# Reciprocal square roots by Newton steps on VectorE, and their inputs squared by ScalarE, in a transformer block

## The chip, the cores and the metric

The kernel runs on one core of a Trainium2 chip. The metric is the device time of one execution in microseconds, as the median of three runs. The engines are named as the profile names them: PE is TensorE, DVE VectorE, ACT ScalarE, POOL GpSimd, SP SyncE, which issues the DMAs. Each engine works through its own instructions in order, and the engines meet by semaphores.

## The reference

For each of 8 batches of 512 tokens of 128 features: a layer norm with modulation, an attention of 16 heads of 64, a second layer norm with modulation, and a mixture of 16 experts with a router. What matters here are the places with a reciprocal square root:

```
m = jnp.mean(x, axis=axis, keepdims=True)
v = jnp.var(x, axis=axis, keepdims=True)
return (x - m) / jnp.sqrt(v + eps)                  # layer norm, twice in a batch

var = jnp.mean(jnp.square(x), axis=-1, keepdims=True)
return x * jax.lax.rsqrt(var + eps) * w             # RMS norm of the attention's input

norm = jnp.linalg.norm(x, axis=-1, keepdims=True)   # of each head of q and of k
normed = x / jnp.maximum(norm, 1e-12)
scale = (gamma + 1.0) * DIM_HEAD ** 0.5
return normed * scale[None, :, None, :]
...
sim = jnp.tanh(sim / SOFTCLAMP) * SOFTCLAMP         # soft clamp ahead of the softmax
```

## The kernel before, in words

Nothing but the input and the output goes through DRAM. The work is a pipeline written out by hand in slots. A slot is one head of one batch, `slot(b, h)`, so there are 128 slots with attention in them; batch -1 is the start-up, and the last slots finish the last batch's feed-forward part. Every engine has its own `slot(b, h)` (POOL L433, ACT L524, PE L660, DVE L952), and these set the order of the work on each engine. Slots of batches 2 to 5 are a loop in the program, the others are written out.

In slot h of batch b the engines work on different things at once. The scores of head h+1 are multiplied (PE, L640 and L641, into the banks S0 and S1), clamped by tanh and exponentiated (ACT, L513 and L522, into the two halves of `pr`). POOL rounds the exponentials of head h to 16 bits (`ph`, L457), DVE takes the rest (`pl = pr - ph`, L1015), and PE multiplies `ph` and `pl` of head h-1 with the values V (L655 to L657, into bank O). DVE divides the sum out (L1026 and L1028, tile `O_sb`), and in odd slots PE transposes two heads of it into bank M7, from which ACT copies `OT` (L582).

Beside it the q and k of a later group of heads are made. Four slots together (one tile of 128 tokens in each, `GH` = 4) make the q and k of four heads. In each slot: PE projects q and k into bank M6 (L617), ACT copies all 512 columns to `qk` (L540), POOL squares them (`sq`, L446) and weighs the k half with `gam` (L450), DVE sums the squares of each head (`ss`, L986); PE then projects V into the same bank M6, and ACT and DVE take it from there (L562 and L997). In batch -1 and 0 ACT squares from PSUM instead of POOL (L545). Once in four slots, after slots 0, 4, 8 and 12, DVE clamps the 32 sums of a token (`nx`, L1096) and POOL raises them to the power -0.5 (`hn`, L497, in `powers`). In slots 0 and 4 four more columns ride along, the variances of the next batch's layer norm and RMS norm. Later POOL multiplies `qk` with `hn` (L476) and splits the product into two 16-bit parts (L481 and L485), which a DMA transposes.

The layer norm ahead of the feed-forward part has its own power (L500, in slot 3), and DVE applies it and the first one to the tokens (`standardize`, L935). Slots 7 to 15 carry the feed-forward part of the batch before: bank M7 goes round between gate and up products of half the tokens (PE), tanh (ACT, L599), two multiplications (DVE, L1043 and L1049), the same for the other half, the spread weights of the experts (PE, L816) and their product (DVE, L1011, `hj`), and in odd slots the transposes to `OT`. In slots 6 and 7 DVE does the routing in many small instructions.

A word on `settled()` in the code: a DVE instruction that reads what the one ahead of it wrote waits on DVE's own semaphore for it.

## Time and profile before

| what | value |
|---|---|
| median of three runs | 1425.99 us (1424.76 to 1426.65) |
| the profiled execution | 1424.32 us, of which the span is 1422.2 us |
| granted TensorE clock, mean | 0.867 of full |
| PE busy | 1033.3 us, 73% |
| DVE busy | 943.4 us, 66% |
| ACT busy | 734.5 us, 52% |
| POOL busy | 1233.5 us, 87% |

The share of busy time is a mean over the span. Of the 40 slices of the span, POOL is busy for 90% or more in 33, and the last three show next to nothing of it: there only the last feed-forward part is left. A busy time may hold time in which an instruction had started and stood, and a busy PE is not PE at its peak.

### The profile page before, as it was taken

The page shows a single profiled execution, that of the slowest core. Times are in us where ns is not written, and L with a number is a line of the kernel's source. Part 1 is how long each engine was busy: PE and PEld are TensorE (multiplying, and loading weights), DVE is VectorE, ACT ScalarE, POOL GpSimd, SP SyncE. Part 2 cuts the span into 40 slices and gives each one's busy share as a digit, 9 for nine tenths or more (in the row PEclk, how much of TensorE's full clock was granted, in tenths as well). Part 3 has the DMA queues.
Part 4 walks back from the last instruction along what each step waited for, and adds up shares of the span by engine and source line. Part 5 has one row for each costly group of instructions (what it writes and reads, how often), then busy time and mean ns, then how long its engine had stood idle before and what let it go on. Part 6 is the DMA issues. An engine that isn't in the chain of part 4 may idle for free. (4 is left out here: it accounts for less than half of the span.)

```text
span 1422.2 us, 26739 instructions
## 1 busy us (share of the span) xinstructions
PE 1033.3 (73%) x9638; PEld 711.7 (50%) x9638; DVE 943.4 (66%) x1623; ACT 734.5 (52%) x1044; POOL 1233.5 (87%) x817
## 2 busy tenths in 40 slices
PE   3566656778876778777778688776977578787867
PEld 2334444556544555545545455444654456555544
DVE  4655556676766765866677766767766666577646
ACT  1356664655535564645555555455654455645621
POOL 3999999999989999999999999999998999998210
PEclk9978898888987897968899788978888789988988
DMA  4223232212221121312114121212212112123000
GB/s 165 45 60 45 45 46 38 60 31 38 45 60 38 38 45 25 68 38 42 34 30 84 23 45 38 58 42 45 38 30 53 38 38 46 31 64 47 10 16 8
DMA packets 154815, 63.70 MB, mean 45 GB/s; under 512 B 137280, under 2 KB 149568, under 8 KB 154560
## 3 DMA queue, kind: packets, MB, share of 16 engines
q1 hardware_dynamic: 154688, 61.98, 21.8%
q8 instruction: 84, 1.38, 0.4%
q14 instruction: 43, 0.35, 0.1%
HBM read 9.52 MB, written 2.10 MB: 8 GB/s over the span
## 5 line engine op out<-in xcount | busy, mean ns | idle before, releaser
L1015 DVE TENSOR_TENSOR pl<-pr,ph 128x2048 f16<-128x2048 f32 x128 | 351.7, 2748 | 43.3 <-POOL ph L457 43.3
L457 POOL TENSOR_SCALAR ph<-pr 128x2048 f16<-128x2048 f32 x128 | 244.8, 1913 | 53.9 <-ACT pr L522 53.8
L513 ACT ACTIVATE pr<-S 128x1024 f32<-128x1024 f32 x256 | 260.9, 1022 | 9.7 <-DVE pl L1015 9.2
L522 ACT ACTIVATE pr<-pr 128x1024 f32<-128x1024 f32 x256 | 262.8, 1056 | 0.0
L655 PE MATMUL O<-Vh,ph 128*128 128x65 f16 x2048 | 226.3, 204 | 22.3 <-DVE O_sb L1028 22.3
L640 PE MATMUL S<-QK 128*128 128x512 f16 x512 | 220.6, 431 | 15.0 <-issue 10.8
L497 POOL TENSOR_TENSOR hn<-nx,half 128x32 f32<-128x32 f32 (+2 forms) x34 | 219.0, 6441 | 11.5 <-DVEq L1101 11.4
L656 PE MATMUL O<-Vl,ph 128*128 128x64 f16 x2048 | 225.7, 202 | 0.0
L657 PE MATMUL O<-Vh,pl 128*128 128x65 f16 x2048 | 225.7, 203 | 0.0
L655 PEld LDWEIGHTS O<-Vh,ph 128*128 128x128 f16 x2048 | 201.7, 104 | 28.2 <-DVE pl L1015 24.9
L641 PE MATMUL S<-QK,KS 128*128 128x512 f16 x512 | 215.3, 421 | 0.0
L656 PEld LDWEIGHTS O<-Vl,ph 128*128 128x128 f16 x2048 | 202.6, 105 | 5.2 <-issue 2.5
L481 POOL TENSOR_SCALAR qks<-qk 128x512 f16<-128x512 f32 x128 | 179.6, 1403 | 27.0 <-POOL qk L476 21.4
L657 PEld LDWEIGHTS O<-Vh,pl 128*128 128x128 f16 x2048 | 202.3, 104 | 0.0
L540 ACT ACTIVATE qk<-M 128x512 f32<-128x512 f32 x116 | 69.3, 598 | 242.4 <-PE M L619 242.4
L986 DVE TENSOR_REDUCE ss<-sq 128x8 f32<-128x512 f32 x128 | 87.1, 681 | 149.8 <-POOL sq L446 136.8
L485 POOL TENSOR_TENSOR qks<-qk,qks 128x512 f16<-128x512 f32 x128 | 158.3, 1236 | 10.7
L476 POOL TENSOR_TENSOR qk<-qk,hn 128x512 f32<-128x512 f32 x128 | 151.6, 1184 | 0.0
L450 POOL TENSOR_TENSOR qk<-qk,gam 128x256 f32<-128x256 f32 x128 | 126.7, 989 | 16.1 <-ACT sq L545 8.2
L446 POOL TENSOR_TENSOR sq<-qk 128x512 f32<-128x512 f32 x101 | 131.7, 1304 | 3.1 <-ACT qk L540 3.1
L997 DVE SCALAR_TENSOR_TENSOR Vl<-M,rV,Vh 128x256 f16<-128x256 f32 x120 | 57.5, 479 | 78.6 <-ACT Vh L562 77.2
L582 ACT ACTIVATE OT<-M 128x512 f32<-128x512 f32 x64 | 38.2, 598 | 136.5 <-PE M L626 136.5
(194 smaller groups left out, 2177.3 us busy)
## 6 DMA issues: line engine op xcount, KB each, us to landing
KS<-QK SPq DMA_DIRECT2D x64, 256.0 KB, 3.7
x_in<-in_x SPq DMA_DIRECT2D x8, 256.0 KB, 3.1
QK<-qks SPq DMA_TRANSPOSE x128, 3.1
x<-in_x SPq DMA_DIRECT2D x8, 256.0 KB, 3.3
out<-hb SPq DMA_DIRECT2D x8, 256.0 KB, 2.4
pr<-in_wqkv SPq DMA_DIRECT2D x1, 1536.0 KB, 8.9
OT<-in_wg SPq DMA_DIRECT2D x1, 576.0 KB, 11.5
OT<-in_wu SPq DMA_DIRECT2D x1, 576.0 KB, 12.4
```

What stands on the lines that cost most here:

```text
L457: nc.gpsimd.tensor_scalar(ph[:, h % 2].rearrange("p a q -> p (a q)"), pr[:, h % 2].rearrange("p a q -> p (a q)"), 1.0, 0.0, ALU.mult, ALU. ...
L481: nc.gpsimd.tensor_scalar(qks[:, (h + 7) % 2, :, 0, :], qk[:, par, t].rearrange("p r (h d) -> p (r h) d", d=DH), 1.0, 0.0, ALU.mult, ALU.a ...
L485: nc.gpsimd.tensor_tensor(qks[:, (h + 7) % 2, :, 1, :], qk[:, par, t].rearrange("p r (h d) -> p (r h) d", d=DH), qks[:, (h + 7) % 2, :, 0, ...
L497: nc.gpsimd.tensor_tensor(hn[:, cols], nx[:, cols], half[:, cols], ALU.pow).then_inc(hn_rdy, 1)
L513: nc.scalar.activation(pr[:, k, 2 * u:2 * u + 2, :], S[u][:], ACT.Tanh, scale=QSCALE * QSCALE / SOFTCLAMP).then_inc(tanh_d, 1)
L522: nc.scalar.activation(half, half, ACT.Exp, scale=SOFTCLAMP * DH ** -0.5).then_inc(exp_d, 1)
L640: mm(S[u][:, a, :], QK[:, r // GH, 1, r % GH, ks], QK[:, r // GH, 0, r % GH, :], start=True, stop=False)
L641: last = mm(S[u][:, a, :], KS[:, r, ks], QK[:, r // GH, 0, r % GH, :], start=False, stop=True)
L655: mm(o, ph[:, k % 2, t, qs], Vh[:, t, k, :], start=(t == 0), stop=False)
L656: mm(o[:, 0:DH], ph[:, k % 2, t, qs], Vl[:, t, k, :], start=False, stop=False)
L657: last = mm(o, pl[:, k % 2, t, qs], Vh[:, t, k, :], start=False, stop=(t == NT - 1))
L1015: V.tensor_tensor(pl[:, h % 2], pr[:, h % 2], ph[:, h % 2], ALU.subtract).then_inc(plo_rdy, 1)
```

## The change

The powers leave POOL. A function `newton` on DVE makes the reciprocal square root of a group in ten instructions (a shift, a subtraction from a constant, and three Newton steps of which the last instruction stands apart), each waiting for the one before. The operands lie in unused columns of bank O (`n1x`, `n1t`, `floor`, `n1m`) or, for the second layer norm, of bank ACC (`n2x`, `n2t`, `n2m`), with one tile in SBUF (`ny`). `inverse_roots` calls it once in four slots, between the reciprocal and the multiplication that give `O_sb`. The second norm's steps are spread over slot 3. ACT now applies the norms to the tokens (Identity with scale and bias), squares for the RMS norm, and makes the small copies `modA`, `modC` and `rV`. ACT squares q and k from bank M6 in every batch and copies the q half alone; DVE multiplies the k half by `gam` out of bank M6 (`kg_d`). The projection of V, and in the start-up the next one of q and k, wait for that multiplication where they waited for ACT's copy. In the start-up q and k are projected into bank M6 and no longer into O.

```diff
-                    if live(b, h, 11):
...
-                            nc.gpsimd.tensor_tensor(sq[:], qk[:, par, t].rearrange("p r n -> p (r n)"),
-                                                    qk[:, par, t].rearrange("p r n -> p (r n)"),
-                                                    ALU.mult).then_inc(sq_d, 1)
-                            pool.wait_ge(sq_d, a + 1 - SQUARES_ACT)
-                        nc.gpsimd.tensor_tensor(qk[:, par, t, 1], qk[:, par, t, 1], gam[:, GW * g:GW * g + GW],
-                                                ALU.mult).then_inc(kg_d, 1)
...
-                def powers(b, h):
...
-                        nc.gpsimd.tensor_tensor(hn[:, cols], nx[:, cols], half[:, cols], ALU.pow).then_inc(hn_rdy, 1)
...
+                        act.wait_ge(nb1_rdy, b + 2)
+                        for t in range(NT):
+                            nc.scalar.activation(xh[:, t, :], x_in[:, t, :], ACT.Identity, scale=hn[:, 0, NW + t:NW + t + 1],
+                                                 bias=nb1[:, t:t + 1]).then_inc(xh_rdy, 1)
...
-                        nc.scalar.activation(qk[:, par, i].rearrange("p r n -> p (r n)"), proj_banks(b)[0][:],
-                                             ACT.Copy).then_inc(qk_ev, 1)
-                        if isinstance(b, int) and a < SQUARES_ACT:
-                            if a:
-                                act.wait_ge(ss_rdy, a)
-                            nc.scalar.activation(sq[:], proj_banks(b)[0][:], ACT.Square).then_inc(sqa_d, 1)
+                        nc.scalar.activation(qk[:, par, i, 0], proj_banks(b)[0][:, 0:GW], ACT.Copy).then_inc(qk_ev, 1)
+                        if not isinstance(b, int) or a:
+                            act.wait_ge(ss_rdy, a)
+                        nc.scalar.activation(sq[:], proj_banks(b)[0][:], ACT.Square).then_inc(sqa_d, 1)
...
                         elif live(b, h, 12):
-                            pe.wait_ge(qk_ev, s + 13)
...
+                            pe.wait_ge(kg_d, s + 13)
...
+                def newton(X, T, Y, steps):
+
+                    for k in steps:
+                        v = settled()
+                        if k == 0:
+                            done(v.tensor_single_scalar(T.bitcast(I32), X.bitcast(I32), 1, ALU.arith_shift_right))
+                        elif k == 1:
+                            done(v.tensor_scalar(Y.bitcast(I32), T.bitcast(I32), -1.0, MAGIC, ALU.mult, ALU.add))
+                        elif k % 3 == 2:
+                            done(v.tensor_tensor(T, Y, X, ALU.mult))
+                        elif k % 3 == 0:
+                            done(v.scalar_tensor_tensor(T, T, -0.5, Y, ALU.mult, ALU.mult))
+                        else:
+                            done(v.scalar_tensor_tensor(Y, T, 1.5, Y, ALU.add, ALU.mult))
+
+                def inverse_roots(b, h):
...
+                    if norms:
+                        dve.wait_ge(ss_rdy, HEADS * b + h + 8 + GH)
+                        done(settled().tensor_tensor(n1x[:, 0:NW].rearrange("p (t n) -> p t n", n=2 * GH), ss[:, par],
+                                                     floor.rearrange("p (t n) -> p t n", n=2 * GH), ALU.max))
+                    newton(X, T, Y, range(10))
+                    if live(b, h, 3):
+                        dve.wait_ge(qn_d, HEADS * b + h + 4)
+                    settled().scalar_tensor_tensor(hn[:, par, cols], T, 1.5, Y, ALU.add, ALU.mult).then_inc(hn_rdy, 1)
...
+                    if live(b, h, 12):
...
+                        dve.wait_ge(sqa_d, a + 1)
...
+                        V.tensor_tensor(qk[:, par, i, 1], proj_banks(b)[0][:, GW:2 * GW], gam[:, GW * g:GW * g + GW],
+                                        ALU.mult).then_inc(kg_d, 1)
...
+                            moments(x1)
+                            done(settled().tensor_scalar(n2m, mv[:, :, 0], -1.0, None, ALU.mult))
+                            done(settled().tensor_scalar(n2x, mv[:, :, 1], LN_EPS, None, ALU.add))
+                        newton(n2x, n2t, ny[:, 0:NT], ((), (0, 1), (2, 3), (4,), (5, 6), (7, 8), (), (9,))[p])
```

POOL, in the loop over batches, at the end of a slot 8 and in the next slot, before; `sq`, `gam` and `hn` are as above, and `REGISTER_ALU` is the counting of a wait:

```order
L485 TENSOR_TENSOR qks<-qk,qks 128x8x64
L370 REGISTER_ALU
L497 TENSOR_TENSOR hn<-nx,half 128x32
L370 REGISTER_ALU
L446 TENSOR_TENSOR sq<-qk 128x512
L449 REGISTER_ALU
L450 TENSOR_TENSOR qk<-qk,gam 128x256
L370 ISA
L457 TENSOR_SCALAR ph<-pr 128x2048
```

The same place on POOL in the change (L437 is the rounding to `ph`, L466 the second part of the split):

```order
L466 TENSOR_TENSOR qks<-qk,qks 128x8x64
L367 ISA
L437 TENSOR_SCALAR ph<-pr 128x2048
L454 REGISTER_ALU
L457 TENSOR_TENSOR qk<-qk,hn 128x512
```

Three instructions between two roundings are gone. DVE, slot 8 in the loop, from `pl` to the first multiplication of the next slot, before:

```order
L1015 TENSOR_TENSOR pl<-pr,ph 128x2048
L1026 RECIPROCAL rd<-O 128x4
L908 REGISTER_ALU
L1028 TENSOR_TENSOR O_sb<-O,rd 128x4x64
L1040 REGISTER_ALU
L1043 SCALAR_TENSOR_TENSOR xh<-xh,M 128x256
```

The same place on DVE in the change; of the ten steps of `newton` the first stands here (L929), and nine more of the same shape follow where the dots are:

```order
L1054 TENSOR_TENSOR pl<-pr,ph 128x2048
L1065 RECIPROCAL rd<-O 128x4
L949 TENSOR_SCALAR O<-ms 128x32
L906 REGISTER_ALU
L960 TENSOR_TENSOR O<-ss,O 128x32
L906 REGISTER_ALU
L929 TENSOR_SCALAR O<-O 128x32
...
L965 SCALAR_TENSOR_TENSOR hn<-O,ny 128x32
L1067 TENSOR_TENSOR O_sb<-O,rd 128x4x64
L1079 REGISTER_ALU
L1082 SCALAR_TENSOR_TENSOR xh<-xh,M 128x256
```

Thirteen instructions, each waiting for the one before, now stand between the reciprocal and `O_sb`, and ahead of the next slot's feed-forward multiplication. In every slot, DVE's sum of squares is now followed by the k half; the rows of the change in the same slot:

```order
L1015 TENSOR_REDUCE ss<-sq 128x8
L1023 REGISTER_ALU
L1026 TENSOR_TENSOR qk<-M,gam 128x256
L1079 REGISTER_ALU
L1082 SCALAR_TENSOR_TENSOR xh<-xh,M 128x256
```

Before, the rows L986 and L1043 stood there with the clamp L1096 between them in slot 8 alone.

## Rows read from the trace of the kernel before

**Rows 1.** The page's busy times of the engines, with shares of the span:

```profile
PE 1033.3 (73%) x9638; PEld 711.7 (50%) x9638; DVE 943.4 (66%) x1623; ACT 734.5 (52%) x1044; POOL 1233.5 (87%) x817
```

**Rows 2.** The page's groups: busy us, mean ns, then idle before and releaser:

```profile
L497 POOL TENSOR_TENSOR hn<-nx,half 128x32 f32<-128x32 f32 (+2 forms) x34 | 219.0, 6441 | 11.5 <-DVEq L1101 11.4
...
L450 POOL TENSOR_TENSOR qk<-qk,gam 128x256 f32<-128x256 f32 x128 | 126.7, 989 | 16.1 <-ACT sq L545 8.2
L446 POOL TENSOR_TENSOR sq<-qk 128x512 f32<-128x512 f32 x101 | 131.7, 1304 | 3.1 <-ACT qk L540 3.1
```

**Rows 3.** POOL's timeline across two slots: start us, us, engine, line, instruction:

```profile
685.72 1.89 POOL L457 TENSOR_SCALAR ph<-pr 128x2048 f16<-128x2048 f32 x1
...
699.99 1.90 POOL L457 TENSOR_SCALAR ph<-pr 128x2048 f16<-128x2048 f32 x1
...
708.91 1.90 POOL L457 TENSOR_SCALAR ph<-pr 128x2048 f16<-128x2048 f32 x1 [0.32 <-ACT pr L522]
```

**Rows 4.** POOL's, then DVE's timeline in one slot of batch 0:

```profile
138.16 1.90 POOL L457 TENSOR_SCALAR ph<-pr 128x2048 f16<-128x2048 f32 x1
...
141.16 2.54 POOL L481 TENSOR_SCALAR qks<-qk 128x512 f16<-128x512 f32 x1
...
144.89 0.73 POOL L450 TENSOR_TENSOR qk<-qk,gam 128x256 f32<-128x256 f32 x1
145.59 1.90 POOL L457 TENSOR_SCALAR ph<-pr 128x2048 f16<-128x2048 f32 x1
...
140.09 3.12 DVE L1015 TENSOR_TENSOR pl<-pr,ph 128x2048 f16<-128x2048 f32 x1 [0.37 <-POOL ph L457]
```

**Rows 5.** Two lines of DVE: shortest, median and longest duration of their instructions:

```profile
L1015 DVE TENSOR_TENSOR pl<-pr,ph x128: 2274/2879/3302, 81.3 to 1361.1; 128x2048 f16<-128x2048 f32 x128
...
L1096 DVE TENSOR_TENSOR nx<-ss,clamp x32: 191/216/1817, 38.2 to 1273.8; 128x32 f32<-128x32 f32 x32
```

**Rows 6.** DVE's timeline of small dependent instructions with operands in PSUM:

```profile
638.60 0.23 DVE L1248 TENSOR_REDUCE ACC<-ACC 128x4 f32<-128x64 f32 x1
638.86 0.17 DVE L1249 TENSOR_SCALAR ACC<-ACC 128x4 f32<-128x4 f32 x1
```

**Rows 7.** Groups by line and shape: busy us, mean ns, then idle before:

```profile
L986 DVE TENSOR_REDUCE ss<-sq 128x8 f32<-128x512 f32 x128 | 87.1, 681 | 149.8 <-POOL sq L446 136.8 <-issue 8.1 <-ACT sq L545 4.7
...
L997 DVE SCALAR_TENSOR_TENSOR Vl<-M,rV,Vh 128x256 f16<-128x256 f32 x120 | 57.5, 479 | 78.6 <-ACT Vh L562 77.2 <-issue 1.1
...
L1028 DVE TENSOR_TENSOR O_sb<-O,rd 128x256 f32<-128x256 f32 x128 | 54.3, 425 | 4.4
...
L935 DVE TENSOR_SCALAR xh<-x,mv,hn 128x128 f32<-128x128 f32 x32 | 34.3, 1132 | 14.6 <-POOL hn L500 14.6
...
L935 DVE TENSOR_SCALAR xh<-x_in,mv,hn 128x128 f32<-128x128 f32 x32 | 27.6, 895 | 0.0
...
L1096 DVE TENSOR_TENSOR nx<-ss,clamp 128x32 f32<-128x32 f32 x32 | 23.3, 729 | 4.5 <-DVE ss L986 3.9
...
L545 ACT ACTIVATE sq<-M 128x512 f32<-128x512 f32 x15 | 9.0, 599 | 39.7 <-DVE ss L986 39.7
```

**Rows 8.** POOL's, then DVE's timeline late in the last batch:

```profile
1312.61 1.90 POOL L457 TENSOR_SCALAR ph<-pr 128x2048 f16<-128x2048 f32 x1 [3.48 <-ACT pr L522]
...
1356.96 1.90 POOL L457 TENSOR_SCALAR ph<-pr 128x2048 f16<-128x2048 f32 x1 [4.53 <-ACT pr L522]
...
1337.01 0.42 DVE L1043 SCALAR_TENSOR_TENSOR xh<-xh,M 128x256 f32<-128x256 f32 x1 [1.50 <-ACT xh L599]
```

**Rows 9.** Stretches: length, busy us of PE, PEld, DVE, ACT, POOL, then granted clock:

```profile
79.37:224.36 144.99, 91.21 (x1036) 64.65 (x1037) 83.09 (x102) 91.70 (x125) 140.10 (x88) 0.84 0.30 47
727.49:803.46 75.97, 58.78 (x530) 38.35 (x531) 52.68 (x90) 38.83 (x54) 70.82 (x47) 0.81 0.23 48
803.46:894.73 91.27, 69.31 (x687) 50.58 (x682) 64.52 (x112) 51.10 (x75) 85.33 (x57) 0.88 0.21 41
1229.43:1282.44 53.01, 38.94 (x358) 25.06 (x356) 32.22 (x45) 25.51 (x34) 51.84 (x32) 0.84 0.28 58
```

More of the change, by code:

```diff
@@ L112, in block_kernel @@
         aux = sb("aux", [P, SEQ])
[L113 to L114 removed]
+        hn = sb("hn", [P, 2, NW + NT])
+        ny = sb("ny", [P, NW + NT])
+        nb1, nb2, rs2 = sb("nb1", [P, NT]), sb("nb2", [P, NT]), sb("rs2", [P, NT])
         rV = sb("rV", [P, NT])
[L116 to L119 removed]
+        ms = sb("ms", [P, NT])
         ss = sb("ss", [P, 2, NT, 2 * GH])
@@ L176, in quiet @@
             return ACC[:, at:at + n].rearrange("p (t e) -> p t e", e=shape[1])
-        n2x, n2t = ACC[:, 0:NT], ACC[:, NT:2 * NT]
+        n2x, n2t, n2m = (ACC[:, NT * i:NT * (i + 1)] for i in range(3))
+        AT = NT * (DH + 1) + 4
+        n1x, n1t, floor, n1m = (O[:, AT + at:AT + at + n] for at, n in
+                                ((0, NW + NT), (NW + NT, NW + NT), (2 * (NW + NT), NW), (3 * NW + 2 * NT, NT)))
         sco_p, scb_p, gs_p, eq_p = quiet(0, NT, E), quiet(64, NT, E), quiet(128, NT, NG), quiet(144, NT * NG, NG)
@@ L487, in slot @@
                                                 qks[:, (h + 7) % 2, :, 0, :], ALU.subtract).then_inc(qlo_rdy, 1)
-                    powers(b, h)
-                def powers(b, h):
-                    norms = h % GH == 0 and live(b, h, 8)
-                    tokens = h in (0, 4) and batch(b + 1)
-                    if norms or tokens:
-                        cols = slice(0 if norms else NW, NW + NT if tokens else NW)
-                        hold(pool, nx_rdy, GROUPS * b + GROUPS + h // GH + 1)
-                        nc.gpsimd.tensor_tensor(hn[:, cols], nx[:, cols], half[:, cols], ALU.pow).then_inc(hn_rdy, 1)
-                    if h == 3 and batch(b - 1):
-                        pool.wait_ge(n2_rdy, b)
-                        nc.gpsimd.tensor_tensor(hn[:, NW + NT:], nx[:, NW + NT:], half[:, NW + NT:],
-                                                ALU.pow).then_inc(n2_pow, 1)
                 run(pool, slot)
@@ new lines, in inverse_roots @@
+                def inverse_roots(b, h):
+                    norms = h % GH == 0 and live(b, h, 8)
+                    tokens = h in (0, 4) and batch(b + 1)
+                    if not norms and not tokens:
+                        return
+                    par = ((h + 8) // GH) % 2
+                    cols = slice(0 if norms else NW, NW + NT if tokens else NW)
+                    X, T, Y = n1x[:, cols], n1t[:, cols], ny[:, cols]
+                    if h == 8:
+                        done(V.tensor_scalar(floor.rearrange("p (t n) -> p t n", n=2 * GH),
+                                             ms[:].unsqueeze(2).to_broadcast((P, NT, 2 * GH)),
+                                             NORM_MIN * NORM_MIN, None, ALU.mult))
+                    if tokens and h == 0:
+                        settled()
+                        done(V.tensor_scalar(n1x[:, NW:], mv[:, :, 1], LN_EPS, None, ALU.add))
+                        done(V.tensor_scalar(n1m, mv[:, :, 0], -1.0, None, ALU.mult))
+                    if tokens and h == 4:
+                        done(V.tensor_copy(n1x[:, NW:], ms[:]))
+                    if norms:
[6 more added lines that the diff above has]
+                    settled().scalar_tensor_tensor(hn[:, par, cols], T, 1.5, Y, ALU.add, ALU.mult).then_inc(hn_rdy, 1)
+                    if tokens and h == 0:
+                        hold(dve, hn_rdy, GROUPS * b + GROUPS + 1)
+                        V.tensor_tensor(nb1[:], hn[:, par, NW:], n1m, ALU.mult).then_inc(nb1_rdy, 1)
```

146 lines of the change are left out of this document (60 added, 86 removed).

## The prediction

> **What bounds the kernel now.** I read four views: the busy times, the costliest groups, POOL's and DVE's timelines over some slots, and the stretches of a batch. In the busy times the reader is to see that POOL is far ahead, at 1233.5 us of 1422.2, 87%, and that PE and DVE follow at 1033.3 and 943.4 us [rows 1]. In the groups, three lines are what the change takes from POOL: 219.0 us in 34 powers, 126.7 in weighing k and 131.7 in squares [rows 2]. The timeline shows what a power makes of a slot: from one rounding to `ph` to the next it is 14.27 us where a power lies between (685.72 to 699.99), 8.92 where none does [rows 3].
>
> POOL's durations are not all work. In a slot of batch 0, which has no feed-forward part and no squares on POOL, the slot is 7.43 us long (138.16 to 145.59). DVE's `pl` begins as `ph` ends and takes 3.12 us, to 143.21; POOL's L481 begins meanwhile and ends only at 143.70 [rows 4]. Unhindered, `pl` takes 2.27 us, and its median is 2.88 [rows 5]. So the two take turns, and POOL's work and `pl` add up. The clamp L1096, a small DVE instruction with both inputs in SBUF, shows it too: 0.19 us at its shortest, 1.82 at its longest [rows 5]. Small ones with operands in PSUM stand at 0.23 and 0.17 us [rows 6].
>
> **What the change takes away.** From POOL: 219.0 + 126.7 + 131.7 = 477 us of 1233.5 [rows 1, 2]. POOL then has 756 us. In batch 0 the floor that it and `pl` set for a slot falls from 7.43 by the 0.73 of the weighing to 6.7 us [rows 4]. From DVE go the layer norms' multiplications, 34.3 + 27.6 us, and the clamp's 23.3, together 85 us [rows 7].
>
> **What it adds to DVE.** The k half: 128 instructions of 256 columns, one operand in PSUM. The nearest row is `O_sb`, of the same size out of the same kind of bank, 425 ns [rows 7]: 54 us. The Newton steps: 34 calls of 12 dependent instructions, a few more in slots 0, 4 and 8, and 14 a batch for the second layer norm, some 560 in all. Dependent ones begin 0.26 us apart after one that reads 64 columns, and one of 4 columns takes 0.17 [rows 6]; with 32 or 36 columns I take 0.24, so 2.9 us for a call and 134 us in all. Bounds: 0.20 (the 4-column instruction and a hop), 112 us; 0.73, the mean of the clamp [rows 7], 409 us. I take the low side, since the steps have operands in PSUM. DVE's sum is 943 - 85 + 54 + 134 = 1046 us.
>
> The trace shows 0.17 us for a small instruction with its operand in PSUM [rows 6]. The Trainium skill speaks against moving operands there: by "VectorE: DVE Perf Modes", the section on the TRN2 errata, a VectorE instruction costs 58 cycles beside its columns out of SBUF and 120 out of PSUM, at 0.96 GHz. By that rule, as an estimate, 560 instructions cost 36 us more than they would with operands in SBUF, 0.8 us a call. The rows already hold whatever PSUM costs, so the sum stays by them.
>
> **What it adds elsewhere.** ACT squares 512 columns in 101 more slots, 599 ns each [rows 7], 61 us, and 20 more for the norms, less some 25 for copying half as much. ACT is at 52% [rows 1]; this lies beside other work, except where something waits behind it. Two waits are new. The V projection waits for the square and then the k half, where it waited for the copy. And DVE's own queue waits for the square, with a feed-forward multiplication, `Vl`, `hj` and `pl` behind it. The end of the last batch shows the cover: its slots have no q, k or V, and DVE stands 1.50 us there ahead of the second gate half [rows 8]. The sum of squares (0.68) and the k half (0.42) fit into that gap [rows 7]. If ACT's square is late, the cover is gone and the two cost up to 1.1 us a slot.
>
> **What is late next.** Those late slots are not bound by POOL: six take 1356.96 - 1312.61 = 44.35 us, 7.39 each [rows 8]. They are held by bank M7's round and by DVE's order of `hj`, `pl`, `O_sb` and the next slot's multiplication. A full feed-forward slot adds to that round `Vl` (0.48) [rows 7], some 0.3 of waiting for `Vh` behind the square, and some 0.45 in which `pl` stands for a POOL instruction in flight (between nothing and the 0.85 of 3.12 less 2.27) [rows 4, 5]. That makes 8.6 to 8.65 us. A Newton call stands in DVE's series, ahead of `O_sb` and the next slot's multiplication, so its 2.9 us add; the other engines run ahead meanwhile and give back some 0.5 in the next slot: 2.4 net, against 14.27 - 8.92 = 5.35 for a power [rows 3].
>
> **The sum,** stretch by stretch [rows 9], against the span of 1422.2 us:
> - Start-up, to 79.4 us: two powers leave POOL's chain, two calls enter DVE's, which is splitting weights. -4 (bounds -10 and +8).
> - Batch 0, 145.0 us: 16 slots lose 0.73, -12. Four powers of some 5.6 us become calls of which a third is hidden, 1.9: -15.
> - Batches 1 to 6, 1229.43 - 224.36 = 1005 us. Feed-forward slots, 91.3 us a batch: nine lose 0.25, two lose 2.95 besides, -8.2. The other seven, 76.0 us: POOL loses 1.8 a slot (the square and the weighing), of which I take 1.0, since DVE has norms and routing there, -7.0; two powers, -5.9. In all -21.1 a batch, -127.
> - First slots of batch 7, 53.0 us: two powers and three other slots, -7.
> - From 1282.4 on, 139.8 us: neither squares nor powers are left, 0.
>
> The sum is -165, a span of 1257. The profiled execution took 1424.3, 2.1 more than its span, and the median, 1426.0, lies 1.7 above that: 1260 us. A batch is then 167.2 - 21.1 = 146.1 us. DVE had 117.2 us in it and gets 6.8 for the k half and 16 for the steps, less 10.6: 129 us, 88%. PE has 128.1, also 88% [rows 9]. That is tight, but below the 93% that POOL reaches there.
>
> **The rivals.**
> 1. *The engines pack better.* The waits dissolve once POOL is not in them, and DVE runs at 93% as POOL does now: 129 / 0.93 = 139 us a batch, so 6 x 7 = 42 less, and some 10 less in batches 0 and 7: 1208 us. For it: DVE's long idle times wait for POOL. Against it: PE would be at 92%, at a granted clock of 0.81 to 0.88 in these stretches [rows 9].
> 2. *The series is longer.* The square comes late, and the sum of squares, the k half and `Vl` all add to the late slots' round: 7.39 + 0.68 + 0.42 + 0.48 + 0.45 = 9.4 us. Over 54 feed-forward slots 0.8 each is +43, and 28 calls that give nothing back are +14: 1317 us. Slots without a power would be slower than now, and the gain come from the powers alone.
> 3. *Slower than before: the steps take turns with POOL.* If a step pays what the clamp pays, 0.73 - 0.19 = 0.54 us [rows 5, 7], that is 560 x 0.54 = 302 us in DVE's series, and the kernel lands at 1562. It decides from a step of 0.24 + 165 / 560 = 0.53 us on; below that the change is still a gain. Against it: the small instructions on PSUM, in the same loop and beside POOL, stay near 0.2 [rows 6].
> 4. *The k half holds bank M6.* It stands in DVE's order behind the first gate half. If that is late, V and the next q and k are late, and PE with them: another 0.8 us in 100 slots over rival 2, 1400 us.
>
> **How the numbers follow.** My forecast, 1260 with a range of its own of 1225 to 1300, gets 0.60; rival 1 0.15, rival 2 0.18, rival 3 0.03, rival 4 0.04. The range 1205 to 1320 leaves out the far halves of rivals 1 and 2 and all of 3 and 4. A difference of 0.2%, 3 us, is about what a measurement of this kernel can tell from none. Faster: 0.95, all but rival 3 and the worst of 4. Within: 0.01. Slower: 0.04.
>
> **What would show it.** POOL's busy time near 760 us, and no powers, squares and weighing on it. Newton steps that begin 0.24 us apart, beside POOL or not; 0.5 would be rival 3. The k half at 0.42. Slots of batch 0 at 6.7 to 7, feed-forward slots at 8.6 and with a call at 11; 8.0 in the mean of a batch would be rival 1, 9.4 rival 2. DVE busy for over 80% of the span, and its wait ahead of the k half small: a large one is rival 2. A wait of the V projection for the k half of more than 80 us in all would be rival 4. The forecast is wrong if the time is outside 1225 to 1300, or if slots without a power gain nothing or more than 1.5 us.

## The result, and the profile after

The changed kernel takes 1356.34 us (median of four runs, 1355.35 to 1357.36), the kernel before took 1425.38 beside it. The ratio is 0.9516, with a 95% interval from 0.95 to 0.9533: 69 us faster, where 165 were forecast. The profiled execution took 1357.36 us, of which the span is 1355.6.

The page of the changed kernel: engines, then the groups that matter, with busy us and mean ns, then idle before and releaser:

```profile
PE 1013.8 (75%) x9638; PEld 701.4 (52%) x9638; DVE 937.6 (69%) x2157; ACT 794.8 (59%) x1241; POOL 678.9 (50%) x545
...
L437 POOL TENSOR_SCALAR ph<-pr 128x2048 f16<-128x2048 f32 x128 | 246.1, 1922 | 500.2 <-ACT pr L489 500.2
L1054 DVE TENSOR_TENSOR pl<-pr,ph 128x2048 f16<-128x2048 f32 x128 | 314.6, 2458 | 0.0
...
L1026 DVE TENSOR_TENSOR qk<-M,gam 128x256 f32<-128x256 f32 x128 | 54.4, 425 | 171.7 <-ACT sq L541 171.7
L613 PE MATMUL M<-wqkv_sb,hV 128*128 128x256 f32 x120 | 50.7, 422 | 163.3 <-DVE qk L1026 163.3
...
L541 ACT ACTIVATE sq<-M 128x512 f32<-128x512 f32 x128 | 76.1, 594 | 130.8 <-DVE ss L1015 130.7
```

POOL fell from 1233.5 us [rows 1] to 678.9 and now stands 500.2 us ahead of `ph`, waiting for ACT's exponentials. No engine is above 75%: what bounds the kernel is no engine's work but a chain of waits that goes round between them. The waits of the changed kernel (total us, times, longest us) show three links of it:

```profile
PE M L613 <- DVE qk L1026: 194.6, 79, 7.3
DVE qk L1026 <- ACT sq L541: 171.7, 128, 6.9
...
ACT sq L541 <- DVE ss L1015: 130.7, 63, 6.3
```

The kernel before had the last of these links, and PE waiting behind it, in batches -1 and 0 alone, where ACT squared out of PSUM already:

```profile
PE M L617 <- ACT sq L545: 52.6, 15, 11.7
ACT sq L545 <- DVE ss L986: 50.7, 16, 11.6
```

Read backwards: PE may not write V into bank M6 before DVE has taken the k half out of it. DVE takes the k half only after ACT's square. ACT squares only after DVE has summed the square before, since there is one buffer `sq`. The waits cannot be added up, as they lie beside each other, but they say where to look.

Now a call in the feed-forward part, that of slot 8 in batch 4. It reaches into slot 9, which took 12.0 us; a slot's length is here and below the time from POOL's rounding for its head to that for the next. DVE's timeline (start us, us, engine, line, instruction, idle before and releaser); the first dots stand for two small instructions ahead of the steps, the second ones for eight more steps:

```profile
778.07 2.79 DVE L1054 TENSOR_TENSOR pl<-pr,ph 128x2048 f16<-128x2048 f32 x1
780.78 0.17 DVE L1065 RECIPROCAL rd<-O 128x4 f32<-128x4 f32 x1
...
781.30 0.20 DVE L929 TENSOR_SCALAR O<-O 128x32 int32<-128x32 int32 x1
781.54 0.19 DVE L931 TENSOR_SCALAR ny<-O 128x32 int32<-128x32 int32 x1
...
783.60 0.19 DVE L965 SCALAR_TENSOR_TENSOR hn<-O,ny 128x32 f32<-128x32 f32 x1
783.71 0.41 DVE L1067 TENSOR_TENSOR O_sb<-O,rd 128x256 f32<-128x256 f32 x1
784.04 0.41 DVE L1082 SCALAR_TENSOR_TENSOR xh<-xh,M 128x256 f32<-128x256 f32 x1
784.48 0.42 DVE L1088 SCALAR_TENSOR_TENSOR hb<-xh,M 128x256 f32<-128x256 f32 x1
784.82 0.68 DVE L1015 TENSOR_REDUCE ss<-sq 128x8 f32<-128x512 f32 x1
786.16 0.42 DVE L1026 TENSOR_TENSOR qk<-M,gam 128x256 f32<-128x256 f32 x1 [0.66 <-ACT sq L541]
```

The steps begin 0.23 us apart, the call takes 2.9, the k half 0.42: each as forecast. But behind the call the other engines stand. ACT's timeline of the same stretch, then that of slot 1 of batch 5, where ACT applies the first norm:

```profile
785.53 0.60 ACT L541 ACTIVATE sq<-M 128x512 f32<-128x512 f32 x1 [2.13 <-DVE ss L1015]
...
861.80 1.65 ACT L502 ACTIVATE xh<-x_in,nb,hn 128x128 f32<-128x128 f32 x4 [3.97 <-DVE nb L968]
863.35 0.36 ACT L538 ACTIVATE qk<-M 128x256 f32<-128x256 f32 x1
863.62 0.58 ACT L541 ACTIVATE sq<-M 128x512 f32<-128x512 f32 x1
```

And PE's at the same places, with the first slot of batch 5 between them (in order of time), and a place in the start-up ahead:

```profile
55.14 0.76 PE L613 MATMUL M<-wqkv_sb,hQ 128*128 128x512 f32 x1 [7.33 <-DVE qk L1026]
...
784.96 0.38 PE L613 MATMUL M<-h,wg_sb 128*128 128x256 f32 x1 [1.98 <-DVE hb L1088]
...
848.01 0.61 PE L636 MATMUL S<-QK 128*128 128x512 f16 x1 [3.75 <-issue]
...
864.79 0.47 PE L613 MATMUL M<-wqkv_sb,hV 128*128 128x256 f32 x1 [4.20 <-DVE qk L1026]
```

In slot 1 the whole chain is seen in one piece. DVE's call ends at 861.8 with `nb`. ACT has stood 3.97 us for it, applies the norm, and only then copies and squares (863.62 to 864.20). By its timeline DVE takes the k half at 864.32, and PE, idle for 4.20 us, projects V at 864.79.

The stretches (length, busy us of PE, PEld, DVE, ACT, POOL, then granted clock): start-up, batch 0, slots 0 to 6 and 7 to 15 of batch 4, the end, and two of 4 us.

```profile
0.00:90.40 90.40, 36.24 (x103) 24.08 (x103) 56.98 (x143) 23.86 (x49) 32.40 (x39) 0.98 0.32 91
90.40:214.31 123.91, 90.93 (x984) 62.35 (x984) 82.47 (x158) 89.39 (x132) 97.05 (x65) 0.85 0.28 52
688.14:762.97 74.83, 55.34 (x512) 37.47 (x510) 46.33 (x121) 43.76 (x69) 37.43 (x31) 0.89 0.24 47
762.97:848.94 85.97, 68.51 (x700) 49.15 (x701) 67.21 (x146) 55.61 (x87) 42.19 (x37) 0.95 0.24 45
1286.11:1355.60 69.49, 49.15 (x237) 30.44 (x237) 36.74 (x98) 10.22 (x20) 3.16 (x2) 0.80 0.04 12
...
844.00:848.00 4.00, 0.27 (x3) 0.03 (x1) 2.21 (x3) 2.01 (x3) 0.00 (x0) 0.98 0.36 71
848.00:852.00 4.00, 3.99 (x9) 1.83 (x9) 0.69 (x1) 0.59 (x1) 2.90 (x2) 0.59 0.03 8
```

Against [rows 9], and against the forecast's own sum:

| stretch | change forecast | change measured |
|---|---|---|
| start-up | -4 | 90.4 - 79.4 = +11 |
| batch 0 | -27 | 123.9 - 145.0 = -21 |
| batches 1 to 6 | -127 | 948.0 - 1005.1 = -57 |
| first 15 slots of batch 7 | -7 | 123.8 - 127.5 = -4 |
| the end | 0 | 69.5 - 65.2 = +4 |

In batch 4, which is in the loop in both kernels, slots 0 to 6 went from 76.0 to 74.8 us and slots 7 to 15 from 91.3 to 86.0. The forecast had 12.9 and 8.2 less.

Sorted in another way, batches 1 to 6 tell more. The slots in which a power of q, k and the first norms lay before or in which a call is felt now (0, 1, 4, 5, 8, 9, 12 and 13) went from 554.8 to 489.1 us in all, the other eight of each batch from 450.3 to 459.1 (slot 3 among them, which had the short power of the second layer norm). Those eight gained nothing, although POOL lost the squares and the weighing there.

### The profile page after: what moved, and what is told of

It is laid out like the page before. It is cut to its first block and busy times, and to the rows that moved or that the text cites. A ratio compares the mean times of both kernels' runs of the same rounds, so it can differ in the third digit from the quotient of the medians.

```text
span 1355.6 us, 27317 instructions
## 1 busy us (share of the span) xinstructions
PE 1013.8 (75%) x9638; PEld 701.4 (52%) x9638; DVE 937.6 (69%) x2157; ACT 794.8 (59%) x1241; POOL 678.9 (50%) x545
## 5 line engine op out<-in xcount | busy, mean ns | idle before, releaser
L437 POOL TENSOR_SCALAR ph<-pr 128x2048 f16<-128x2048 f32 x128 | 246.1, 1922 | 500.2 <-ACT pr L489 500.2
L1054 DVE TENSOR_TENSOR pl<-pr,ph 128x2048 f16<-128x2048 f32 x128 | 314.6, 2458 | 0.0
L636 PE MATMUL S<-QK 128*128 128x512 f16 x512 | 210.3, 411 | 11.5 <-issue 11.0
L1026 DVE TENSOR_TENSOR qk<-M,gam 128x256 f32<-128x256 f32 x128 | 54.4, 425 | 171.7 <-ACT sq L541 171.7
L613 PE MATMUL M<-wqkv_sb,hV 128*128 128x256 f32 x120 | 50.7, 422 | 163.3 <-DVE qk L1026 163.3
L457 POOL TENSOR_TENSOR qk<-qk,hn 128x512 f32<-128x512 f32 x128 | 136.0, 1062 | 55.8 <-DVE hn L965 55.5
L466 POOL TENSOR_TENSOR qks<-qk,qks 128x512 f16<-128x512 f32 x128 | 152.1, 1188 | 10.7
L541 ACT ACTIVATE sq<-M 128x512 f32<-128x512 f32 x128 | 76.1, 594 | 130.8 <-DVE ss L1015 130.7
L462 POOL TENSOR_SCALAR qks<-qk 128x512 f16<-128x512 f32 x128 | 123.4, 964 | 27.0 <-POOL qk L457 21.4
L613 PEld LDWEIGHTS M<-wqkv_sb,hV 128*128 128x128 f32 x120 | 24.2, 202 | 213.3 <-DVE qk L1026 208.3
L538 ACT ACTIVATE qk<-M 128x256 f32<-128x256 f32 x128 | 48.9, 382 | 133.6 <-PE M L615 133.6
L613 PE MATMUL M<-wqkv_sb,hQ 128*128 128x512 f32 x128 | 90.1, 704 | 34.7 <-DVE qk L1026 31.3
## 6 DMA issues: line engine op xcount, KB each, us to landing
OT<-in_wg SPq DMA_DIRECT2D x1, 576.0 KB, 11.5
```

The source lines that it names most:

```text
L437: nc.gpsimd.tensor_scalar(ph[:, h % 2].rearrange("p a q -> p (a q)"), pr[:, h % 2].rearrange("p a q -> p (a q)"), 1.0, 0.0, ALU.mult, ALU. ...
L457: nc.gpsimd.tensor_tensor(v, v, hn[:, par, t * 2 * GH:(t + 1) * 2 * GH].unsqueeze(2) .to_broadcast((P, 2 * GH, DH)), ALU.mult).then_inc(qn ...
L466: nc.gpsimd.tensor_tensor(qks[:, (h + 7) % 2, :, 1, :], qk[:, par, t].rearrange("p r (h d) -> p (r h) d", d=DH), qks[:, (h + 7) % 2, :, 0, ...
L613: mm(dst, left[0], right[0], start=True, stop=False)
L636: mm(S[u][:, a, :], QK[:, r // GH, 1, r % GH, ks], QK[:, r // GH, 0, r % GH, :], start=True, stop=False)
L1054: V.tensor_tensor(pl[:, h % 2], pr[:, h % 2], ph[:, h % 2], ALU.subtract).then_inc(plo_rdy, 1)
```

## The experiments

### The two parts alone

*Only the powers move,* and with them the application of the norms and the small copies to ACT. POOL squares and weighs as before, ACT copies all of `qk`, and the V projection waits for that copy:

```diff
-                                pe.wait_ge(kg_d, s + 12)
+                                pe.wait_ge(qk_ev, s + 12)
...
+                            nc.gpsimd.tensor_tensor(sq[:], qk[:, par, t]..., ALU.mult).then_inc(sq_d, 1)
```

> The change with POOL squaring q and k and weighing the k half as before, and the V projection waiting for ACT's copy as before; Newton steps on DVE and ACT's small steps stay. The change measured 1356 us. Theory A (the loss against the forecast sits in the new chain through bank M6: projection, copy, square, k half, V projection): POOL bounds the plain slots again at 8.8 us, and each power of 5.35 us becomes a call of 2.4, so 1425 - 30 x 3 = 1335 us, no worse than the change. Theory B (the calls in DVE's series eat what the powers gave): the plain slots are at 8.8 and the call slots near 13, 1400 us or more. The V projection's wait for DVE goes from 163 us to almost nothing under both.

Measured: 1303.43 us, ratio 0.9141 (0.9124 to 0.9157). This part alone gave 122 us.

*Only squares and k half move.* The powers stay on POOL:

```diff
-                            nc.gpsimd.tensor_tensor(sq[:], qk[:, par, t]..., ALU.mult).then_inc(sq_d, 1)
+                        nc.scalar.activation(sq[:], proj_banks(b)[0][:], ACT.Square).then_inc(sqa_d, 1)
...
+                        V.tensor_tensor(qk[:, par, i, 1], proj_banks(b)[0][:, GW:2 * GW], gam[...], ALU.mult).then_inc(kg_d, 1)
```

> The kernel before with only the second part of the change: ACT squares q and k in every batch, DVE weighs the k half out of bank M6, the V projection waits for it; the powers stay on POOL and the norms on DVE. Theory A: plain slots gain little, the power slots stay at 13 to 14 us, 1395 to 1420 us, and the V projection waits for the k half for over 100 us. Theory B: POOL is relieved of 258 us, plain slots fall towards 8 us: 1425 - 100 x 0.8 = 1345 us or less.

Measured: 1346.86 us, ratio 0.9452 (0.9435 to 0.9469), 78 us less. Its V projection waits for the k half:

```profile
PE M L599 <- DVE qk L974: 195.3, 68, 12.8
```

Each part is a gain by itself, but together they give 69 us, less than either. On top of the powers, the second part costs 53 us. So the powers' part without the second does not lose, and the 195 us of waiting are the second part's, with the powers on POOL or not.

### The chain through bank M6

*Two buffers for the squares.*

```diff
-        sq = sb("sq", [P, 2 * GW])
+        sq = sb("sq", [P, 2, 2 * GW])
...
-                            act.wait_ge(ss_rdy, a)
+                            act.wait_ge(ss_rdy, a - 1)
```

> The change with two buffers for the squares, so that ACT's square of one tile of tokens no longer waits for DVE's sum over the one before (131 us of waiting in the change). Theory A: the chain from projection to V projection shortens where DVE is late, 15 to 40 us off: 1316 to 1341. Theory B: the DVE series is what binds, so ACT's wait is slack, 1350 to 1358.

Measured: 1327.24 us (1320.89 to 1333.52), ratio 0.9295 (0.9262 to 0.9328): 29 us of the loss.

*The k half out of SBUF.* ACT copies both halves, DVE multiplies in place, and V waits for the square alone:

```diff
-                        V.tensor_tensor(qk[:, par, i, 1], proj_banks(b)[0][:, GW:2 * GW], gam[...], ...)
+                        V.tensor_tensor(qk[:, par, i, 1], qk[:, par, i, 1], gam[...], ...)
...
-                            pe.wait_ge(kg_d, s + 12)
+                            pe.wait_ge(sqa_d, s + 12)
```

> The change, but ACT copies q and k whole and DVE weighs the k half in place in SBUF; the V projection waits for ACT's square alone, no longer for DVE. Theory A (the chain through bank M6 is the cost; the powers alone moved gave 1303 us, the second part on top costs 53): one link of the chain goes, 0.4 us of DVE and a hop or two, 1356 - 15 to 30 = 1326 to 1341 us. Theory C (ACT's 101 further squares and DVE's 128 k halves cost as load, wherever they stand): no gain, 1350 to 1365, since DVE's instruction now has two inputs in SBUF and takes turns with POOL.

Measured: 1340.33 us, ratio 0.9411 (0.9392 to 0.943), 16 us less than the changed kernel. The wait moved rather than went:

```profile
PE M L614 <- ACT sq L542: 179.3, 79, 7.3
```

*Square out of SBUF too,* with two buffers for the squares, so that V waits only for ACT's copy; the same work on the same engines as in the changed kernel, except that the copy is twice as wide:

```diff
-                        nc.scalar.activation(sq[:], proj_banks(b)[0][:], ACT.Square).then_inc(sqa_d, 1)
+                        nc.scalar.activation(sq[:, h % 2], qk[:, par, i]..., ACT.Square).then_inc(sqa_d, 1)
...
-                            pe.wait_ge(kg_d, s + 12)
+                            pe.wait_ge(qk_ev, s + 12)
```

> The change, but ACT squares from its copy in SBUF (two buffers for the squares) and DVE weighs the k half in place after it, so that the V projection waits for ACT's copy alone, as in the kernel before. ACT and DVE have the same work as in the change, POOL too. Theory A: the 53 us that the second part cost are given back and part of POOL's relief comes through: 1285 to 1310 us. Theory C: the load is the same, 1340 us or more.

Measured: 1292.55 us, ratio 0.9062 (0.9044 to 0.908): 64 us come back. The first `ph` is at 79.5 us again, as before the change, so the 11 us lost in the start-up were this chain as well. PE still waits in this kernel, but for the copy alone:

```profile
PEld M L615 <- ACT qk L538: 101.5, 70, 8.4
...
PE M L615 <- ACT qk L538: 73.2, 34, 7.9
```

*The same with the k half on POOL:*

```diff
-                        V.tensor_tensor(qk[:, par, i, 1], qk[:, par, i, 1], gam[...], ...)
+                        nc.gpsimd.tensor_tensor(qk[:, par, t, 1], qk[:, par, t, 1], gam[...], ...)
```

> As the run before (squares by ACT from its copy in SBUF, the V projection waits for the copy alone), but POOL weighs the k half as in the kernel before: against the kernel with the powers alone moved (1303 us) only POOL's squares, 132 us, have gone to ACT. Theory A: plain feed-forward slots fall from 8.7 towards 8.1 us and the time to 1265 to 1290 us. Theory C: ACT's squares in its queue ahead of tanh cost what POOL gains, 1295 to 1310.

Measured: 1290.24 us, ratio 0.9058 (0.904 to 0.9076). On which engine the k half is weighed makes no difference that stands out here. What mattered was that bank M6 was held for it. With shorter calls it does make one, as two runs below show: 1254.09 us with the k half on POOL, 1263.64 with it on DVE.

### The calls in DVE's series

*One Newton step of three.* Six dependent instructions fewer in each of 34 calls. The roots are less exact: two steps are left out.

```diff
-                    newton(X, T, Y, range(10))
+                    newton(X, T, Y, range(4))
```

> The change with one Newton step of three in the calls of once in four slots (the norms are less exact): six dependent instructions fewer in each of 34 calls, 1.4 us each, 48 us of DVE's series in all. Theory B (the calls in series bind): 1356 - 40 = 1316 us. Theory A: the calls are largely beside other waits; 1340 to 1352.

Measured: 1288.53 us, ratio 0.9041 (0.9007 to 0.9074). 34 x 6 x 0.23 = 47 us of series were removed, and 68 came back. PE's busy time fell from 1013.8 to 976.5 us, with the same matmuls, and the granted clock rose from 0.914 to 0.947: a part of the gain may have come by way of the clock, which no run separates. So in the changed kernel the steps count in full and more; nothing covers them.

*ACT's norms after the second tanh of slot 1,* so that the copy and square no longer stand behind the wait for `nb1`:

```diff
                     if h == 1 and batch(b + 1):
...
-                        act.wait_ge(nb1_rdy, b + 2)
...
                     tanh(b, h, 1)
+                        act.wait_ge(nb1_rdy, b + 2)
```

> The change with one block of ACT moved: in slot 1 the application of the layer norm to the tokens (four instructions of 128 columns and the wait for DVE's call of slot 0) comes after the second tanh, no longer ahead of the copy and the square of q and k. In the change ACT stands there for 31 us in 8 times. Theory A: copy, square, k half, V projection and values no longer stand behind DVE's call, 4 us a batch, 1356 - 28 = 1328 us. Theory B, or PE's output projection bounding slots 1 and 2: within 5 us of 1356.

Measured: 1352.16 us, ratio 0.9486 (0.9461 to 0.9512). Four us, with an interval that overlaps the changed kernel's (0.95 to 0.9533), and not the 28 that this wait seemed to promise. The 4.20 us of PE in slot 1 had other causes waiting behind that one.

### Where the operands lie

*The steps' scratch in SBUF instead of PSUM:*

```diff
-        n1x, n1t, floor, n1m = (O[:, AT + at:AT + at + n] for at, n in ...
+        scr1 = sb("scr1", [P, 3 * NW + 3 * NT])
+        n1x, n1t, floor, n1m = (scr1[:, at:at + n] for at, n in ...
```

> The changed kernel with the Newton steps' operands (x, t, the floor and the means) in SBUF tiles of their own instead of unused columns of the PSUM banks O and ACC. Nothing else differs. In the changed kernel a step takes 0.19 to 0.20 us and begins 0.23 after the one before. Theory A (the steps are dependent and short, and it is their number that costs; the place of the operands does not matter much): steps stay below 0.30 us in the mean, and the time stays within 0.5% of the changed kernel's 1356, 1350 to 1363. Theory B (rival 3 of the prediction: steps with both inputs in SBUF stand while a POOL instruction is in flight, as the clamp of the kernel before did, 0.19 to 1.82 us and 0.73 in the mean): POOL is busy only half of the time now, so the mean of a step rises by some 0.25 us, 560 steps cost 140 us in a series that binds in part: 1400 to 1490 us. Theory C (operands in SBUF are quicker to reach): steps of 0.12 to 0.16, 25 to 40 us off DVE, 1320 to 1340.

Measured: 1441.2 us, ratio 1.011 (1.0093 to 1.0127), 85 us above the changed kernel and 1.1% above the kernel before. This is the mechanism of rival 3 of the prediction, at a smaller price. The clamp's line in the changed kernel and in this one (duration in ns, shortest, median, longest):

```profile
L960 DVE TENSOR_TENSOR O<-ss,O x32: 185/196/197, 46.0 to 1206.6; 128x32 f32<-128x32 f32 x32
```

```profile
L962 DVE TENSOR_TENSOR scr<-ss,scr x32: 183/193/1893, 46.0 to 1288.1; 128x32 f32<-128x32 f32 x32
```

And one call of this kernel, POOL's and DVE's timelines:

```profile
697.43 1.90 POOL L439 TENSOR_SCALAR ph<-pr 128x2048 f16<-128x2048 f32 x1 [2.23 <-ACT pr L491]
...
697.48 1.89 DVE L962 TENSOR_TENSOR scr<-ss,scr 128x32 f32<-128x32 f32 x1
699.40 0.18 DVE L931 TENSOR_SCALAR scr<-scr 128x32 int32<-128x32 int32 x1
```

DVE's small instruction begins 0.05 us after POOL's and ends when that ends, 1.89 us for 0.19 of work; the next takes 0.18. DVE's busy time rose by 65 us, 0.12 a step over 560 steps, where rival 3 had 0.54; the kernel's time rose by 85. With 32 columns the clamp's mean is 0.66 us here, that of the first step 0.63, and those of the later ones lie between 0.19 and 0.37. By the Trainium skill, "SBUF — State Buffer", the section on who interferes with whom, a VectorE instruction with two SBUF inputs stands while a GpSimd instruction that reads SBUF is in flight, and one with at most one SBUF input, outside the two-port modes, does not; the trace agrees, 0.20 at the longest with one input in PSUM and 1.89 with both in SBUF. The same section of the Trainium skill also counts `tensor_scalar` and copies among those that can stand, in such a mode: L931, with one input, here took up to 1.82 us, where its counterpart with PSUM operands took 0.20.

### The loop

*All batches written out.* The engines' busy instructions are the same in number; 1913 others of 27317 go too, among them those that count the loop's waits in registers:

```diff
-            with eng.Fori(2, NB - 2) as b:
+            for b in range(-1, NB):
```

> The changed kernel with all batches written out: the loop over batches 2 to 5 is gone, the instructions are the same. In the changed kernel PE has 3.75 us at the start of batch 4 in which it waits for nothing that the trace shows (844.3 to 848.0), and the batches inside the loop take 158.9, 160.4, 160.8 and 158.5 us beside 154.5 and 154.8 of the two written-out ones (1 and 6). Theory A (the loop's turn costs PE that gap, and it binds since POOL no longer does): the four batches come down to 155 to 156, the time by 12 to 20 us, 1336 to 1344. Theory B (the gap is covered by other waits): within 4 us of 1356. Theory C (code that is never repeated has to be fetched all along, and shows other gaps): slower than 1356, by up to 20 us.

Measured: 1326.81 us, ratio 0.93 (0.9282 to 0.9319): 29.5 us, nearly twice what was expected. The four batches of the loop took 638.7 us and now take 614.8, 24 us less; the rest came outside the loop, 3 us of it in the end. In batch 4 slot 0 went from 9.4 to 6.8 us, slot 1 from 13.8 to 12.1 and the last slot from 11.5 to 9.2. The 3.75 us without a visible cause [848.01 above, at the turn from batch 4 to 5] came with the turn: PE stands so three times with the loop, 11.0 us in all, and never without. But not all is the turn's. Batch 2, the first pass of the loop, has no turn ahead of it and went from 158.9 to 152.8 us, and only 2.1 of that in its last slot, so what the counting of waits takes stays open. The kernel before has such gaps too, three of 10.8 us in all, but its batches 3 to 5 took 167.0 to 167.2 us, and the written-out 1 and 6 took 165.6 and 167.7; I take it that POOL's queue lay over them, which no run shows. PE's timeline of before:

```profile
728.00 0.60 PE L640 MATMUL S<-QK 128*128 128x512 f16 x1 [3.39 <-issue]
```

By the Trainium skill, "Runtime: NRT & Kernel Launch", the section on instruction fetch, a taken branch to code outside the small window at hand makes the engine wait for a fetch; that fits a gap that goes when the branch goes, but no run here shows the fetch itself or tells it from the counting of waits.

### Putting the repairs together

*Two Newton steps of three,* on the kernel with squares from SBUF and the k half on POOL:

```diff
-                    newton(X, T, Y, range(10))
+                    newton(X, T, Y, range(7))
```

> The kernel in which ACT squares from the copy in SBUF with two buffers, POOL weighs the k half and the V projection waits only for the copy (measured at 1290.24 us), and here each of the 32 calls for q, k and the first norms makes two Newton steps instead of three, three dependent instructions and 0.69 us less. Left out is the third step, whose effect on the roots is below 1e-5. Theory A (the calls in DVE's series bind only where POOL does not cover them; here POOL is busy for 856 us, so a part is covered): 32 x 0.69 = 22 us of series, of which half counts, 1275 to 1283. Theory B (the series binds in full in every call, as in the changed kernel, where 48 us less of it gave 68): 1255 to 1268. Theory C (POOL covers the calls whole): 1287 to 1291.

Measured: 1254.09 us, ratio 0.8812 (0.8791 to 0.8834). 36 us for 34 x 3 x 0.23 = 23 us of series.

*The same, batches written out* (the edit of the loop above):

> The kernel of the run before this one (squares from SBUF, two Newton steps), with all batches written out instead of a loop over four of them. Theory A (the loop's turn costs 3 to 4 us each where nothing covers it, and here little does): 10 to 16 us below that run. Theory B (POOL's queue covers it here): within 3 us of it.

Measured: 1252.62 us, ratio 0.8785 (0.877 to 0.88), 1.5 us and not told apart from none. Slots 0 and 1 of batch 4 gained (10.7 to 7.5 and 10.8 to 10.0 us), slot 13 lost (10.8 to 12.8).

*Two steps in the kernel where only the powers moved:*

> The kernel in which only the powers move (Newton steps on DVE, ACT's small steps; POOL squares and weighs as before; measured at 1303.43 us), with two Newton steps a call instead of three: 32 x 0.69 = 22 us less in DVE's series. Left out is the third step, whose effect on the roots is below 1e-5. In that kernel a slot with a call takes as long as one without in the feed-forward part (8.5 to 9.0 us), except slots 1, 2 and 13. Theory A (POOL's queue and pl together set the slots and cover the calls): 0 to 8 us gained, 1295 to 1303. Theory B (a call binds wherever it stands, as in the changed kernel where 48 us less gave 68): 22 us or more gained, 1265 to 1281.

Measured: 1275.57 us, ratio 0.8953 (0.8938 to 0.8969), 28 us less. I had taken POOL's queue to cover the calls there, since feed-forward slots with and without a call were near 9 us. It covers those of slots 5 and 9. Slot 1 and slot 13 of batch 4 fell from 12.8 to 10.9 and from 11.8 to 9.2 us.

*Two steps with the k half on DVE, in SBUF:*

> The kernel in which the V projection waits only for ACT's copy, ACT squares from SBUF with two buffers and DVE weighs the k half in SBUF (measured at 1292.55 us), with two Newton steps a call instead of three. Left out is the third step, whose effect on the roots is below 1e-5. Theory A (the chain through M6 and the calls are two losses that add): as in the changed kernel, 22 us less in the series give 22 to 36, 1257 to 1271. Theory B (one stood for the other, and with the chain gone the calls are covered): within 8 us of 1292.

Measured: 1263.64 us, ratio 0.8859 (0.8844 to 0.8874), 29 us below the run with three steps. With the chain through M6 gone the calls still count in full: the two losses add.

*Norms late, on the kernel of two steps, squares from SBUF and the k half on POOL:*

> The kernel of two Newton steps, squares from SBUF and the k half on POOL (measured at 1254.09 us), with ACT's four applications of the norm and the wait for nb1 behind the second tanh of slot 1 instead of ahead of the copy of q and k. In the changed kernel the same move gave 4 us. Theory A (ACT's wait holds the copy, and so V and the next scores; the chain hid what the move is worth): 1 to 2 us in each of 7 slots, 1240 to 1247. Theory B (slots 1 and 2 are bound by PE's values and output projection, which need the norms too): within 4 us of 1254, or later by up to 10 since the norms come later.

Measured: 1247.29 us, ratio 0.8747 (0.8732 to 0.8761), 6.8 us. Slot 1 of batches 1 and 2 fell from 10 to 7.5 us, but behind a turn of the loop, in batch 4, slots 0 and 1 went from 10.7 and 10.8 us to 11.4 and 10.3, no less together.

*The same, batches written out:*

> The kernel of two Newton steps, squares from SBUF, the k half on POOL and the norms late (measured at 1247.29 us), with all batches written out. Its batches in the loop took 146.7, 146.8 and 146.5 us (3 to 5), the written-out 1 and 6 took 140.9 and 141.0. Theory A (the turn costs PE some 4 us, and nothing covers it now): the four batches come to 139 to 142, the time to 1223 to 1233. Theory B (as in the kernel without the late norms, later slots give the gain back): within 4 us of 1247.

Measured: 1231.65 us (1227.97 to 1239.75), ratio 0.8646 (0.8606 to 0.8686): 16 us less, and the fastest of all, 125 us below the changed kernel. A batch of it, with the columns of the stretches above:

```profile
623.02:763.04 140.02, 115.25 (x1212) 81.56 (x1210) 106.23 (x236) 102.78 (x157) 101.05 (x82) 0.96 0.28 52
```

PE is busy for 82% of it, at a granted clock of 0.96, and every other engine for less.

*All of it with squares and weighing on POOL:*

> Only the powers moved (POOL squares and weighs), two Newton steps, norms late and all batches written out; with two steps alone it took 1275.57 us. In that run the batches of the loop took 149.1, 147.8 and 149.3 (3 to 5) beside 144.1 and 142.2 (1 and 6). Theory A (turn and norms both count): 5 us from each of three or four batches, and 0.5 to 1 a batch for the norms, 1250 to 1260. Theory B (POOL's queue, at 81%, covers both): within 4 us of 1275. In either case the squares on ACT should stay ahead of it by 15 us or more.

Measured: 1251.13 us (1246.68 to 1253.71), ratio 0.8766 (0.8742 to 0.879). Squares on ACT are worth 19 us once they hold neither the bank nor a single buffer. The second part of the change was right in moving the squares and wrong in what it made wait.

## Why the prediction was wrong

**What bounds before** held. POOL's powers were the most of it: the part with them alone gave 122 us. That the steps with operands in PSUM would stay clear of POOL held too (0.23 us apart, nowhere above 0.21 long). Moving them to SBUF made them stand as rival 3 had said, but at 0.12 us a step and not 0.54.

**The prices of single instructions** held: 2.9 us a call, 0.425 for the k half, the slot of batch 0 at 6.7. POOL's busy time was put too high, 756 against 679: its three instructions between two roundings had been counted with the time for which they stood (L481 fell from 1.40 to 0.96 us in the mean). DVE's was put too high by 108, 1046 against 938. Of that 37 us are the same effect (`pl` fell from 2.75 to 2.46 us), 31 are the steps, busy for 103 us where the 134 counted from start to start, and some 22 are a square and small copies that went to ACT and were not subtracted.

**The estimate of 36 us** for operands in PSUM, worked out from the figures in the Trainium skill's "VectorE: DVE Perf Modes", the section on the TRN2 errata, did not come true. Side by side, undisturbed, the steps took 0.20 us with operands in PSUM and 0.18 to 0.19 in SBUF: 6 to 11 us for 560. The measurement decides.

**The step that failed** is the one on the new waits. The prediction named both, the V projection's wait for square and k half and that of DVE's queue for the square. It then priced this in feed-forward slots only, at 0.3 us, with an upper end of 1.1, and nowhere else. For the other seven slots it subtracted what POOL loses, 12.9 us a batch; in batch 4 they gained 1.1, of which the slots of powers and calls (0, 1, 4 and 5) gave 2.7 and the plain ones lost 1.6. Outside the feed-forward part the reader of the trace would have had to ask not what POOL sheds but how long bank M6 is held: projection, copy, square, k half in a row on three engines, with the square waiting for DVE's sum since `sq` is one buffer. The kernel before had `ACT sq` waiting for `DVE ss` already, 39.7 us over the 15 squares out of bank M6 in batch 0 [rows 7], and PE waited 52.6 us behind it; the change was to make 101 more such squares. That row of `sq` was read for its 599 ns alone. The chain and the single buffer were worth 64 us of the 99 that the forecast missed.

**The calls** were priced at 2.4 us net, on the reasoning that other engines run ahead and give back 0.5. The short calls gave more than one for one (68 for 47, 36, 29 and 28 for 23). In batch 4 slots 9 and 13 stood at 12.0 us, not 11.0, and the plain ones were between 7.3 and 11.5 and not 8.6.

**The loop** had no term. In the kernel before its batches took about as long as the written-out ones; in the changed kernel writing it out gave 29.5 us.

**The start-up** had the wrong sign, +11 for -4, just past the bound of +8. There each projection of q and k waits for the k half ahead of it, 7.33 us in the row shown. The powers' part alone cost 6.8 us there, in which PE waits for a square out of bank M6 behind a single buffer, up to 7.30 us at a time; with squares out of SBUF and two buffers the powers' part cost nothing there, and the second part alone did not either.

**The end** took 4.3 us more, of which PE's busy time is 3.5 (49.15 for 45.67 with as many matmuls), at a granted clock of 0.80 for 0.87.

**The rivals.** Rival 2, the late square, had the sign and the mechanism, and its last sentence came true over batches 1 to 6: the slots without a power or a call took 8.8 us more in all, and the gain came from the others. Of single slots it does not hold as a rule (in batch 4 slots 2 and 7 lost 2.8 and 2.1 us, slots 6 and 10 gained 2.1 and 1.5). Its 1317 was too low. Rival 4 had named its sign, a wait of the V projection of more than 80 us, and 194.6 came. Its mechanism was the nearest to what happened and had a chance of 0.04. Its place was off: the k half was late because of sum and square ahead of it, not because of the gate half, and its price, 1400, was too high. The range ended at 1320, below the result.

How the missing 99 us split exactly stays open. The edits are worth 64 (chain), 29.5 (loop) and 68 (two Newton steps left out) each by itself on the changed kernel, and more than the miss together: they lie partly over each other, as the loop's 29.5 us, then 1.5, then 16 show.

## What to carry to other kernels

Before moving an operation to read from PSUM directly, write down how long the bank is then held, and on which engines' queues, and look for every single buffer in that row; it can cost more than the copy that it saves. When an engine at 87% is relieved, search the trace for waits that its queue covered (short unexplained gaps, waits at a loop's turn) and price them: here no other engine took over as a bound, a chain did. And a series of short dependent instructions on the engine that everyone waits for is to be counted in full.

## What the runs showed of the hardware

At the turn of the loop a stretch in which PE hardly worked is followed by one at a low granted clock: 0.27 us busy of 4 at 844 to 848, then 3.99 us busy of 4 at a clock of 0.59, which is mostly the lower of the two levels, 1.2 GHz. The first matmul of the scores there takes 0.61 us [848.01], where the mean of its group is 0.41. So this gap of PE cost more than its length. That a shorter series of DVE gave more than its own time may come from such gaps; no run separates it.
